# Four convolution taps on ScalarE, four kept tiles in the expert choice, and weight remainders one step behind

**Trace summary.** The page is one execution under the profiler, slowest core; times in us unless marked ns, Lnnn a source line. Parts: engine busy times, 40 slices in busy tenths (PEclk is TensorE's granted clock), DMA queues, the critical chain, the costliest instruction groups (busy, mean ns, idle before and its releaser), DMA issues. The chain is left out here.

```text
span 3384.7 us, 39608 instructions
## 1 busy us (share of the span) xinstructions
PE 2937.5 (87%) x11767; PEld 1807.5 (53%) x11767; DVE 2469.7 (73%) x4229; ACT 1828.9 (54%) x3255; POOL 1939.7 (57%) x1529
## 2 busy tenths in 40 slices
PE   7788888289899898998698999699999779999999
PEld 3344443133344343333376777477777556777676
DVE  2888887579999999999567766456556456666665
ACT  1455554166556565665176777455555445555554
POOL 1888886356777777677574555132323235555555
PEclk9899999599999999999898999899999989999999
DMA  1000000022112121221103210343433164444543
GB/s 43 5 5 5 10 5 1 30 75 76 63 75 76 63 76 63 75 76 64 75 1 81 71 32 20 117 150 113 138 122 129 61 158 105 105 113 113 114 109 90
DMA packets 105716, 245.46 MB, mean 73 GB/s; under 512 B 7706, under 2 KB 46235, under 8 KB 92835
## 3 DMA queue, kind: packets, MB, share of 16 engines
q1 hardware_dynamic: 105506, 242.93, 24.5%
HBM read 205.55 MB, written 37.36 MB: 72 GB/s over the span
## 5 line engine op out<-in xcount | busy, mean ns | idle before, releaser
L753 POOL TENSOR_TENSOR hc<-hs,Cs 128x1024 f32<-128x1024 f32 x256 | 603.3, 2361 | 274.6 <-DVE hs L1123 266.6
L1123 DVE TENSOR_TENSOR_SCAN hs<-dA,dbx 128x1024 f32<-128x1024 f32 x256 | 584.6, 2284 | 21.0 <-ACT dA L1047 2.0
L2356 POOL TENSOR_TENSOR x_hl<-x_hf,x_hh 128x512 fp32r<-128x512 f32 x272 | 352.2, 1297 | 315.5 <-ACT x_hh L2488 314.0
L1047 ACT ACTIVATE dA<-dl,negA 128x510 f32<-128x510 f32 x512 | 339.0, 712 | 320.7 <-DVE hs L1123 320.2
L868 PE MATMUL PY<-hc,ident 128*128 128x512 f32 x1024 | 494.0, 605 | 12.4 <-POOL hc L753 10.5
L1117 DVE TENSOR_TENSOR dbx<-du,dbx 128x1024 f32<-128x1024 f32 x256 | 309.1, 1208 | 45.9 <-PE dbx L860 45.2
L2481 ACT ACTIVATE x_s<-xP 128x512 f32<-128x512 f32 x272 | 161.8, 598 | 256.9 <-PE xP L2406 255.9
L1832 POOL TENSOR_TENSOR th2s<-th,ri 128x256 f32<-128x256 f32 x128 | 79.2, 618 | 385.1 <-DVE ri L2133 384.8
L868 PEld LDWEIGHTS PY<-hc,ident 128*128 128x128 f32 x1024 | 195.5, 192 | 182.3 <-issue 131.9
L1340 POOL TENSOR_TENSOR hl<-hb,hh 128x512 fp32r<-128x512 f32 x128 | 183.8, 1453 | 170.1 <-ACT hh L1518 169.2
L2601 DVE TENSOR_TENSOR xP<-xP,x_share 128x512 f32<-128x512 f32 x256 | 177.5, 693 | 129.0 <-PE xP L2412 75.8
(11 more groups left out here) (300 smaller groups left out, 7373.7 us busy)
## 6 DMA issues: line engine op xcount, KB each, us to landing
Cs<-state_outputs SPq DMA_DIRECT2D x64, 1024.0 KB, 4.7
x_share<-expert_shares SPq DMA_DIRECT2D x128, 512.0 KB, 6.5
head_dots<-dots SPq DMA_DIRECT2D x32, 1024.0 KB, 4.5
by_head<-head_dots SPq DMA_DIRECT2D x32, 1024.0 KB, 4.8
wb<-token_weights SPq DMA_DIRECT2D x8, 2048.0 KB, 13.8
x_raw<-in_x_w SPq DMA_DIRECT2D x24, 272.0 KB, 3.1
wb<-in_e_w SPq DMA_DIRECT2D x2, 2048.0 KB, 10.4
w<-in_tok_w SPq DMA_DIRECT2D x16, 192.0 KB, 2.5
```

The source lines that it names most:

```text
L753: nc.gpsimd.tensor_tensor(hc[n % NHC][:, :, :], hs[n % NHS][:, :, :], Cs[k % 2][:, n % CG:n % CG + 1, :].to_broadcast([P, CH, TOK]), ALU.m ...
L1047: ins = nc.scalar.activation(dst[:, :, lo:lo + L - 1], src[:, :, lo:lo + L - 1], ACT.Exp, scale=negA[:, d, c, n:n + 1])
L1123: nc.vector.tensor_tensor_scan(order(d, hs[n % NHS][:, :, :]), order(d, dA[d][n % NDA][:, :, :]), order(d, dbx[n % 2][:, :, :]), 0.0, ALU. ...
L2356: nc.gpsimd.tensor_tensor(hl[k][:, :], hf[g % 3][:, :], hh[k][:, :], ALU.subtract).then_inc(s["hidden_split"], 1)
```

**Starting point.**

| what | value |
|---|---|
| time, median of 3 | 3384.96 us (3384.36 to 3395.14) |
| the profiled execution: time, span | 3386.54 us, 3384.7 us |
| TensorE, matmul | 2937.5 us busy, 87% |
| VectorE | 2469.7 us, 73% |
| ScalarE | 1828.9 us, 54% |
| GpSimd | 1939.7 us, 57% |
| mean granted TensorE clock | 0.952 of full speed |

**Reference program.**

```python
# first: eight layers of a token convolution with a two-layer perceptron
y = conv(h, kw, taps=7, depthwise)           # over the tokens
y = gelu(_ln(y + kb, lg, lb) @ W1 + B1) @ W2 + B2     # 128 -> 384 -> 128
h = h + gm * y
# third: expert choice, 8 experts, each takes its 1024 best tokens
vals, idx = top_k(softmax(x_flat @ Wr, axis=0).T, 1024)
out_e = gelu(x_flat[idx] @ W1 + b1) @ W2 + b2          # 128 -> 512 -> 128
output = zeros.at[idx].add(vals[..., None] * out_e)
# fifth: 64 experts of width 64, the best 6 of each token, and a shared one of width 256
comb = softmax over the top 6 of (xf @ w_gate.T)
routed = einsum(einsum(silu(xf @ w1) * (xf @ w3)) @ w2, comb)
out = routed + silu(xf @ w_sg.T) * (xf @ w_su.T) @ w_sd.T
```

**Modification.** In the token stage ScalarE computes four tap products (taps 3 to 6, two before and two after the scaling of the output), GpSimd only adds the four up, and VectorE chains three taps; the copy of the layer's taps for GpSimd is gone. In the expert choice four tiles are kept and not three, there are two accumulators, GpSimd takes three of four remainders for the tiles 2 and 3, the other remainders of these tiles are spread over VectorE's weighing by a list, and the norms of the first tiles are done two a tile from tile 4 on. In the experts stage the rounding and the remainders of the weights are done one at a time, a remainder one step behind its rounding, and the first products are issued ahead of the turn of the gate.

```diff
-    VT = TAPS - 3
+    VT = TAPS - 4
+    BY_ACT = TAPS - 1 - VT
...
             def side_taps(V, t):
-                if t == 0:
-                    pool.wait_ge(s_wg, V // TILES + 1 if isinstance(V, int) else layer_count[0])
-                pool.wait_ge(s_lt, V + 1)
-                if not isinstance(V, int) or V >= 2:
+                first, second, third = prod[t % 2]
+                pool.wait_ge(s_lt, 2 * V + 1)
+                nc.gpsimd.tensor_tensor(first[:, :], first[:, :], second[:, :], ALU.add).then_inc(s_sc, 1)
+                pool.wait_ge(s_lt, 2 * V + 2)
+                nc.gpsimd.tensor_tensor(third[:, :], third[:, :], last[t % 2][:, :], ALU.add).then_inc(s_sc, 1)
+                if V >= 2:
                     pool.wait_ge(s_cv, V - 1)
-                apart(pool)
-                tmp = lambda x: x[:, :].rearrange("p (b t) -> p b t", b=2)
-                for n in range(2):
-                    k = VT + n
-                    ins = nc.gpsimd.tensor_scalar(tmp(prod[n]), HP[:, 2 * t:2 * t + 2, k:k + L], wg[:, k:k + 1], 0.0,
-                                                  ALU.mult, ALU.add)
-                ins.then_inc(s_sc, 1)
-                pool.wait_ge(s_sc, 2 * V + 1)
-                apart(pool)
-                nc.gpsimd.tensor_tensor(prod[0][:, :], prod[0][:, :], prod[1][:, :], ALU.add).then_inc(s_sc, 1)
                 pool.wait_ge(s_sc, 2 * V + 2)
                 apart(pool)
-                nc.gpsimd.tensor_tensor(side[t % 2][:, :], prod[0][:, :], last[t % 2][:, :], ALU.add
-                                        ).then_inc(s_sd, 1)
+                nc.gpsimd.tensor_tensor(side[t % 2][:, :], first[:, :], third[:, :], ALU.add).then_inc(s_sd, 1)
...
-            def layer_taps(l, V):
-                if not isinstance(V, int) or V > 0:
-                    act.wait_ge(s_sd, V)
-                apart(act)
-                nc.scalar.activation(wg[:, :], dww[:, bass.ds(l, 1), :].rearrange("p o k -> p (o k)"), ACT.Copy
-                                     ).then_inc(s_wg, 1)
-            def last_tap(V, t, l):
-                if isinstance(V, int) and V < TILES:
-                    act.wait_ge(s_y, t + 1)
-                else:
-                    act.wait_ge(s_rd, V - TILES + 1)
-                if not isinstance(V, int) or V >= 2:
-                    act.wait_ge(s_sd, V - 1)
-                apart(act)
-                nc.scalar.activation(last[t % 2][:, :].rearrange("p (b t) -> p b t", b=2),
-                                     HP[:, 2 * t:2 * t + 2, TAPS - 1:TAPS - 1 + L], ACT.Identity,
-                                     bias=lcol[:, 0, bass.ds(l, 1)], scale=dww[:, bass.ds(l, 1), TAPS - 1]
-                                     ).then_inc(s_lt, 1)
-            layer_taps(0, 0)
-            last_tap(0, 0, 0)
-            last_tap(1, 1, 0)
+            def taps_of(V, t, l, half):
+                if half == 0:
+                    if isinstance(V, int) and V < TILES:
+                        act.wait_ge(s_y, t + 1)
+                    else:
+                        act.wait_ge(s_rd, V - TILES + 1)
+                    if not isinstance(V, int) or V >= 2:
+                        act.wait_ge(s_sd, V - 1)
+                    apart(act)
+                for n in (0, 1) if half == 0 else range(2, BY_ACT):
+                    k = VT + n
+                    ins = nc.scalar.activation(prod[t % 2][n][:, :].rearrange("p (b t) -> p b t", b=2),
+                                               HP[:, 2 * t:2 * t + 2, k:k + L], ACT.Identity,
+                                               scale=dww[:, bass.ds(l, 1), k])
+                if half == 1:
+                    ins = nc.scalar.activation(last[t % 2][:, :].rearrange("p (b t) -> p b t", b=2),
+                                               HP[:, 2 * t:2 * t + 2, TAPS - 1:TAPS - 1 + L], ACT.Identity,
+                                               bias=lcol[:, 0, bass.ds(l, 1)], scale=dww[:, bass.ds(l, 1), TAPS - 1])
+                ins.then_inc(s_lt, 1)
+            for t in range(2):
+                for half in range(2):
+                    taps_of(t, t, 0, half)
             def layer(l, first, final=False):
                 V0 = l * TILES
                 for t in range(TILES):
-                    if t + 1 == TILES and not final:
-                        layer_taps(l + 1, V0 + TILES)
                     if t + 2 < TILES:
-                        last_tap(V0 + t + 2, t + 2, l)
+                        ahead = (V0 + t + 2, t + 2, l)
                     elif not final:
-                        last_tap(V0 + t + 2, t + 2 - TILES, l + 1)
+                        ahead = (V0 + t + 2, t + 2 - TILES, l + 1)
+                    else:
+                        ahead = None
                     if t == 0:
                         evac_y(V0 + TILES - 1, TILES - 1, 0 if first else l - 1, first)
-                        if not first:
-                            scale_out(V0 - 2, TILES - 2, l - 1)
-                            gelu(V0 - 1, TILES - 1, l - 1)
                     else:
                         evac_y(V0 + TILES + t - 1, t - 1, l, False)
-                        if t >= 2:
-                            scale_out(V0 + t - 2, t - 2, l)
-                        elif not first:
-                            scale_out(V0 - 1, TILES - 1, l - 1)
+                    if ahead:
+                        taps_of(*ahead, 0)
+                    if t >= 2:
+                        scale_out(V0 + t - 2, t - 2, l)
+                    elif not first:
+                        scale_out(V0 + t - 2, t - 2 + TILES, l - 1)
+                    if ahead:
+                        taps_of(*ahead, 1)
+                    if t >= 1:
                         gelu(V0 + t - 1, t - 1, l)
+                    elif not first:
+                        gelu(V0 - 1, TILES - 1, l - 1)
...
-    KEPT = 3
+    KEPT = 4
...
+        def by_pool(g):
+            return HC + 1 if 2 * E <= g < 4 * E else HC
+        def pool_lows(g, f):
+            return sum(by_pool(x) for x in range(g)) + f + 1
+        def vector_lows(g, f):
+            return sum(FC - by_pool(x) for x in range(g)) + f - by_pool(g) + 1
...
             def low(g):
-                for f in range(HC):
+                for f in range(by_pool(g)):
...
-                    if T == 2 and e in (4, 7):
-                        root((e - 4) // 3)
-                    if T >= 3 and e == 4:
-                        root(T - 1)
+                    if T >= KEPT and e in (4, 7) and (T, e) != (TILES - 1, 7):
+                        root(2 * (T - KEPT) + e // 7)
...
-                pe.wait_ge(s["pool_low" if f < HC else "dve_low"], HC * g + f % HC + 1)
+                if f < by_pool(g):
+                    pe.wait_ge(s["pool_low"], pool_lows(g, f))
+                else:
+                    pe.wait_ge(s["dve_low"], vector_lows(g, f))
                 apart(pe)
...
-            unit(2, 0, {3: 2, 6: 1}, {6: 2})
-            unit(3, 1, {2: 1}, {1: 2, 6: 1})
-            for q in range(2, TILES // 2):
-                for i in range(2):
-                    unit(2 * q + i, i, {1: 1}, {5: 1})
+            unit(2, 0, {5: 2}, {})
+            unit(3, 1, {1: 2, 5: 1}, {})
+            unit(4, 0, {2: 1}, {5: 4})
+            unit(5, 1, {1: 1}, {0: 4, 5: 3})
+            unit(6, 0, {1: 1}, {0: 3, 5: 2})
+            unit(7, 1, {1: 1}, {0: 2, 5: 1})
...
-                    if isinstance(T, int) and T == 3 and e == 2:
-                        store(1)
-                    if not (isinstance(T, int) and T < 2) and e == 7:
-                        store(T - (2 if isinstance(T, int) and T == 2 else 1))
+                    if T >= KEPT and e == 7:
+                        store(2 * (T - KEPT))
+                    if T > KEPT and e == 2:
+                        store(2 * (T - KEPT) - 1)
...
+                if f < by_pool(g):
+                    return
                 dve.wait_ge(s["gelu_done"], FC * g + f + 1)
                 apart(dve)
-                if f + 1 == FC and not (isinstance(g, int) and g < 2 * E):
+                if f + 1 == FC and g >= 2 * E:
                     nc.vector.tensor_copy(hh[:, f, :], hb[:, f, :]).then_inc(s["high_done"], 1)
                     dve.wait_ge(s["high_done"], g - 2 * E + 1)
                     apart(dve)
                 nc.vector.tensor_tensor(hl[:, f, :], hb[:, f, :], hh[:, f, :], ALU.subtract).then_inc(s["dve_low"], 1)
+            LOWS = {1: 18, 4: 19, 7: 20, 9: 21, 11: 22, 14: 23, 16: 24, 18: 25, 20: 26, 22: 27, 24: 28, 26: 29, 28: 30,
+                    30: 31, 31: 32}
...
-                early = isinstance(g, int) and g < KEPT * E
+                early = g < KEPT * E
                 dve.wait_ge(s["u_ready" if early else "out_read"], (1 if early else FC) * (g + 1))
                 if e == 0:
                     dve.wait_ge(s[f"wb_loaded{ti}"], 16 * T_half[0])
-                dst = acc if e == 0 else part[i]
```

(94 more changed lines are left out.)

**Forecast.** The prediction took GpSimd and VectorE to set the token stage's pace, ScalarE afterwards, and TensorE to lose time in both expert stages; 26 + 20 + 15 = 61 us less gave 3324 us, range 3295 to 3360 us.

**Outcome.** The edit saved 2.5% of the run time.

| kernel | median | lowest to highest |
|---|---|---|
| before, timed beside the change | 3388.93 us | 3384.36 to 3395.14 us |
| after | 3305.81 us | 3304.88 to 3306.28 us |

The ratio is 0.9754, with a 95% interval of 0.9738 to 0.9771: 83 us less, faster. The profiled execution of after took 3306.16 us, its span is 3304.3 us.

The account below looks back on a forecast made before the run.

Parts of the forecast that it names:

- Token stage: Token stage: ScalarE becomes the tightest engine, a tile takes 7.2 us instead of 7.6; 64 tiles give 26 us.
- Expert choice: Expert choice: a kept tile more, fewer VectorE remainders, two accumulators, norms put off let TensorE run ahead; 20 us of 31 back.
- Experts stage: Experts stage: one remainder a step, one step late, removes most of VectorE's 28.7 us behind ScalarE; 15 us of 30 back.
- The rival forecast for a slower kernel: Token stage: ScalarE's waits do not overlap its new taps, 8.3 us a tile, costing 45 us, about 3395 us; slower 0.04.

**Why the time fell by 83 us, and why the sum was right for partly wrong reasons.**

**Main cause.** The token stage got 55.1 us shorter, because VectorE has one tap less and no longer waits for GpSimd's sum of the taps (36.7 us in 350 us before, none after), both at ScalarE's cost; the experts stage got 27.4 us shorter, because one DMA store no longer stands ahead of a load in its queue; the expert choice got nothing. The forecast of 3324 us, in a range of 3295 to 3360 us, stands 18 us above the 3306 us measured, and its three terms, 26, 20 and 15 us, measured 55, 0 and 27 us. They are off by 29, 20 and 12 us, and the middle one the other way than the outer two: that the sum came so near is in part luck.

**Token stage: the mechanism was right in the main, the size half of what came.** The forecast saw that GpSimd and VectorE set the pace and that ScalarE has room for three more products. The step that failed was that ScalarE then becomes the tightest engine, with waits of its own, so that a tile takes 7.2 us. ScalarE's work grew from 4.0 to 5.85 us a tile (179 to 295 us busy in 340 us), and not to 6.5 to 6.9 us: a product without a bias took 0.724 us and not 0.82 us, and an instruction that follows at once begins about 0.1 us before the one ahead of it ends (a product of 0.71 us began at 204.77 us, the next at 205.39 us). The new products filled the time in which ScalarE used to wait for TensorE's results: these waits went from 165 us in 350 us to 38 us in 290 us. A tile takes 6.74 us and not 7.61 us, and 64 tiles give 55 us. One more product on ScalarE for each tile, 45 us of work, made the kernel 9.9 us slower: ScalarE is near its limit, but not the pace. VectorE is, with 320 us busy in 340 us, and GpSimd, with 316 us, close behind: with one of ScalarE's products given back to VectorE as a fourth tap, and one addition less on GpSimd, the stage was 30.5 us longer. The other 24.6 us come with GpSimd's relief from its two products and from its wait for the copy of a layer's taps. About half of them are that wait: with this copy made early in the kernel before, the token stage was 12.2 us shorter. That the remaining 12 us are GpSimd's two products is argued from the difference; no run took them alone. What the forecast did not see is that VectorE's work hardly shrank, from 6.46 to 6.34 us a tile: the tap of 0.8 us went, but its addition to the residual sum took 1.60 us on average and not 1.00 us, because it began while a GpSimd operation ran in 42 of 43 tiles of a stretch of 290 us, and ended 0.55 us after that one.

**Expert choice: 20 us were forecast, +0.4 us was measured.** The loss was read rightly: TensorE waits while VectorE works off the kept tiles. The step that failed is that a kept tile more and three remainders on GpSimd would let TensorE run ahead and keep the lead. In the 100 us of the catch-up, which begins 120 us after the start of the stage, TensorE did 28 matmuls more, but the rest, with 26 fewer to do, took as long as before, while VectorE works off the fourth kept tile and the norms of the earlier ones: 164 us busy there and not 150 us. Over the stage TensorE waited 3.8 us less and was busy 4.2 us longer, for the same matmuls. The third remainder on GpSimd is the part of the change that costs: with two remainders for each engine the stage took 447.8 us, with the third one left out altogether 439.4 us, against 456.5 us as changed and 456.1 us before. So the rest of the change in this stage is worth about 8 us, and moving the remainder takes them back. How it costs them is shown in part. VectorE's additions of 128x512 take 0.69 us, or up to 1.8 us when they begin while a GpSimd operation runs; from 100 us after the start of the stage to its end, 31 such operations (additions, multiplications, subtractions) were longer than 1.3 us in the changed kernel, 13 in the kernel before. Each of them began during a GpSimd operation and ended 0.5 to 0.6 us after it. But with two remainders each 28 and with the third left out 24 were long all the same, so their number alone is not the reason. What did change is TensorE's clock in the 100 us of the catch-up: 0.90 with the third remainder on GpSimd, 1.00 with two each and 0.98 with it left out. Of the 8.7 us that two remainders each save, 8.1 us are shorter busy time of TensorE and 0.5 us are less waiting. The low clock is not tied to the remainder as such: the kernel before had 0.88 there, with two remainders each and single waits of up to 7.7 us. In the changed kernel TensorE was busy 5.4 of the 10 us from 1782.8 us on, with a wait of 4.6 us for a remainder of VectorE, and the clock of these and the next 10 us was 0.83 on average, with stretches at 0.50; with two remainders each its longest wait was 3.1 us and the clock stayed at 1.00.

The Trainium skill says in "SBUF — State Buffer", section "SBUF: two separate sides", that a VectorE operation with two inputs in SBUF and a GpSimd operation that reads SBUF lock each other out for a whole instruction, and in "Perfetto Trace Analysis", section "Optimizing Scalar/DVE Operations", that moving work between these two engines might not help. The traces agree with both: an addition to the residual sum on VectorE that began while a GpSimd operation ran ended 0.54 to 0.56 us after that one, in all 65 such cases of the two stretches of the token stage, and the moved remainder made the expert choice no shorter.

**Experts stage: 15 us were forecast, 27.4 us came, from another line.** The forecast took its gain from the weights: VectorE stood 28.7 us in order behind ScalarE's roundings, and one remainder a step, one step late, was to remove most of that. It did not. VectorE's waits for the three roundings still add up to 22.6 us in the first 100 us of the stage, against 29.5 us before, as its groups of this stretch in the changed kernel show. These 100 us hold 242 matmuls before and after, and TensorE's wait for GpSimd's remainders (x_hl) went from 20.2 us to 27.5 us there, the last two lines, before and after:

```profile
L2596 DVE TENSOR_TENSOR x_w1l<-x_raw,x_w1h 128x544 fp32r<-128x544 f32 x8 | 8.6, 1073 | 10.4 <-ACT x_w1h L2479 10.4
L2596 DVE TENSOR_TENSOR x_w3l<-x_raw,x_w3h 128x544 fp32r<-128x544 f32 x7 | 8.2, 1171 | 5.6 <-ACT x_w3h L2479 5.6
L2596 DVE TENSOR_TENSOR x_w2l<-x_raw,x_w2h 128x544 fp32r<-128x544 f32 x7 | 7.5, 1078 | 6.6 <-ACT x_w2h L2479 6.6
...
L2422 PE MATMUL xPO<-x_hh,x_w2h 128*128 128x512 f32 x22 | 11.0, 499 | 20.2 <-POOL x_hl L2356 20.2
L2426 PE MATMUL xPO<-x_hh,x_w2h 128*128 128x512 f32 x22 | 10.5, 476 | 27.5 <-POOL x_hl L2360 27.5
```

The gain came from the one line that the forecast did not price: the store of the next tile's shares goes out at group 7 and not at group 6. With that line alone put back, the kernel took 3329 us and the stage 686.4 us, 26 us more than the 660.4 us of the change, and VectorE waited 37.3 us again, six times, for the last group of shares. The chain of waits of the kernel before had named this transfer; it showed 2% of the span for the loads of the shares.

**The rival forecast for a slower kernel**, ScalarE's waits adding to its new work in the token stage, fell with the same rows: it would have needed 8.3 us a tile, and with the waits filled a tile took 6.74 us.

**What to carry to other kernels.**

An engine's waits can be filled: before counting its new load as a new limit, see what its idle time waited for, and whether the new work has its inputs by then. A queue that waits for one thing holds back everything issued behind it, so read the queue's own order whenever VectorE waits for a load, and price every moved line of a diff, also the one that moves a store by one place. Work moved between VectorE and GpSimd has to be measured in both directions: here one moved subtraction cost what the rest of the change had gained in its stage. And a busy time can hold waiting: VectorE's 320 us of 340 include additions that stood behind GpSimd's.

**What the runs showed of the hardware that I had not expected.**

- The same addition on VectorE (128x512, 32 bits, both inputs and the output in SBUF) takes 0.68 us, or as long as a GpSimd operation that began first still runs, and 0.55 us more. In the token stage the addition to the residual sum took 0.68 us or 1.33 us before the change, half of the tiles each, and 1.63 us in most tiles after it, though its code is the same; the first two pairs of lines are from before, the third from after. In the second pair VectorE began first, and GpSimd's addition took 1.71 us and not 1.27 us. Of these additions that took over 1.2 us, 23 from 150 to 500 us before and 42 from 150 to 440 us after, every one began while a GpSimd operation ran and ended 0.54 to 0.56 us after it.

```profile
213.72 1.27 POOL L189 TENSOR_TENSOR prod<-prod 128x512 f32<-128x512 f32 x1
214.21 1.32 DVE L490 TENSOR_TENSOR HP<-HP,yo 128x512 f32<-128x512 f32 x1
...
221.12 0.68 DVE L490 TENSOR_TENSOR HP<-HP,yo 128x512 f32<-128x512 f32 x1
221.21 1.71 POOL L189 TENSOR_TENSOR prod<-prod 128x512 f32<-128x512 f32 x1
...
200.41 1.27 POOL L178 TENSOR_TENSOR prod<-prod,last 128x512 f32<-128x512 f32 x1
200.60 1.63 DVE L483 TENSOR_TENSOR HP<-HP,yo 128x512 f32<-128x512 f32 x1
```

With four taps on VectorE the addition was back at a mean of 0.678 us, and the taps took 1.12 us instead of 0.76 us: which operation is long changes with the order of the work.

- The granted clock can be worth as much as the waits: in the expert choice, 9 of the 17 us that the third remainder on GpSimd costs, against leaving it out, are TensorE's longer busy time, and 8 are waiting.
- ScalarE's product without a bias took 0.724 us, with a bias 0.802 us, for the same 128x512 from the same tile.
